# Order of the near rows, the sums and the first chunk's near step in a pairwise-feature tower

**Profiler page.** How to read it: one execution, slowest core, us unless ns; L and a number is a source line. 1 busy time by engine, 2 the same in 40 slices (tenths; PEclk the granted TensorE clock), 3 DMA queues, 4 the chain that set the end, 5 groups by cost and what they waited for, 6 DMA issues and landing times.

```text
span 476.4 us, 10424 instructions
## 1 busy us (share of the span) xinstructions
PE 404.4 (85%) x4156; PEld 386.3 (81%) x4156; DVE 278.6 (58%) x548; ACT 140.5 (29%) x350; POOL 230.2 (48%) x238
## 2 busy tenths in 40 slices
PE   0842996889869997899969996999799996989987
PEld 0732986779869997899959996999799996989986
DVE  1758994489826772578545882677257845473120
ACT  3140024322213324333403521332433341242321
POOL 6777777777777773777177726775000000000000
PEclk9957698789879999899989998999989998999999
DMA  5946891897045631664055604562164305630000
GB/s 163 253 100 172 226 230 48 211 243 168 8 112 146 170 85 34 187 160 126 3 145 165 193 8 108 151 171 81 40 181 127 107 6 149 184 114 13 3 0 2
DMA packets 45418, 57.07 MB, mean 120 GB/s; under 512 B 9758, under 2 KB 23129, under 8 KB 45114
## 3 DMA queue, kind: packets, MB, share of 16 engines
q1 hardware_dynamic: 37076, 53.19, 39.0%
q0 software_dynamic: 7488, 1.93, 3.8%
q10 hardware_dynamic: 806, 1.28, 1.0%
HBM read 13.70 MB, written 0.00 MB: 29 GB/s over the span
## 4 chain that ended last, share of the span: by engine, by line
PE 69%; issue 9%; DMA 6%; DVE 5%; SPq 5%; POOL 4%; ACT 1%; ACTq 0%; DVEq 0%
PE acc L753 32%; PE top_ps L813 13%; PE wide L796 5%; POOL rows_sb L391 4%; DMA b_sb<-s_sb 4%; PE wide L730 3%; SPq L286 3%; PE top_ps L837 3%; PE wide L772 2%; PE xg_ps L813 2%; PE wide L879 2%; PE top_ps L827 2%; DVE z_sb L513 2%; PE xg_ps L783 2%; DMA a_sb<-s_sb 1%
## 5 line engine op out<-in xcount | busy, mean ns | idle before, releaser
L391 POOL DMA_INDIRECT rows_sb<-in_tbl,ids_sb x234 | 230.0, 983 | 100.2 <-issue 70.1
L753 PE MATMUL acc<-w_sb,z_sb 128*128 128x128 f32 x1536 | 214.7, 292 | 39.5 <-issue 30.7
L753 PEld LDWEIGHTS acc<-w_sb,z_sb 128*128 128x128 f32 x1536 | 198.8, 206 | 44.1 <-issue 42.3
L651 ACT COPY g_sb<-wide 128x320 f32<-128x320 f32 x124 | 89.7, 730 | 232.7 <-PE wide L796 232.7
L513 DVE TENSOR_TENSOR z_sb<-b_sb,a_sb 117x512 f32<-117x512 f32 x192 | 122.7, 688 | 5.4 <-DMA a_sb<-s_sb 3.6
L813 PE MATMUL top_ps<-g_sb,w_sb 128*128 128x128 f32 x546 | 73.6, 280 | 1.6 <-ACT y_sb L671 1.6
L813 PEld LDWEIGHTS top_ps<-g_sb,w_sb 128*128 128x128 f32 x546 | 66.8, 194 | 2.9 <-ACT y_sb L671 1.8
L481 DVE TENSOR_TENSOR near_sb<-s_sb,a_sb 78x512 f32<-78x512 f32 x32 | 22.1, 691 | 73.6 <-DMA z_sb<-near_sb 71.6
L642 ACT COPY left_sb<-wide 128x128 f32<-128x128 f32 x128 | 41.4, 326 | 18.5 <-PE wide L772 18.5
L796 PE MATMUL wide<-xd_sb,x1g_sb 32*128 32x80 f32 x1024 | 35.7, 278 | 4.2 <-DVE x1g_sb L499 4.2
L796 PEld LDWEIGHTS wide<-xd_sb,x1g_sb 32*128 32x128 f32 x1024 | 33.8, 198 | 5.2 <-DVE x1g_sb L499 4.9
(11 more groups left out here) (88 smaller groups left out, 260.6 us busy)
## 6 DMA issues: line engine op xcount, KB each, us to landing
b_sb<-s_sb SPq DMA_DIRECT2D x95, 234.0 KB
a_sb<-s_sb SPq DMA_DIRECT2D x179, 78.0 KB
z_sb<-near_sb SPq DMA_DIRECT2D x32, 132.0 KB
rows_sb<-in_tbl,ids_sb POOLq DMA_INDIRECT x234, 4.9
small_ids_sb<-in_small_ids SPq DMA_DIRECT2D x2, 1152.0 KB, 7.5
hot_ids_sb<-in_hot_ids SPq DMA_DIRECT2D x5, 384.0 KB
w_sb<-in_w SPq DMA_DIRECT2D x2, 640.0 KB
wt_sb<-in_wt SPq DMA_DIRECT2D x2, 512.0 KB, 5.0
```

Source lines behind the costliest of these rows:

```text
L391: nc.gpsimd.indirect_dma_start(rows_sb[:, u, f * DIM:(f + 1) * DIM], None, tables[f], bass.IndirectOffsetOnAxis(ap=ids_sb[:, t, f:f + 1], ...
L651: nc.scalar.copy(kept_samples(c - 1)[:, r], summed(r)).then_inc(g_ready, 1)
L753: last = nc.tensor.matmul(acc[c % 2][:, g * OUT:(g + 1) * OUT], z_sb[:, slot, g * 128:(g + 1) * 128], w0_sb[:, s, :], start=(s == 0 and g ...
```

**Timings so far.**

| | before |
|---|---|
| time, median of 3 runs | 477.39 us (473.45 to 478.39) |
| time of the profiled execution | 478.29 us |
| its span in the trace | 476.4 us |
| TensorE matmuls, busy | 404.4 us (85%) |
| TensorE weight loads, busy | 386.3 us (81%) |
| VectorE, busy | 278.6 us (58%) |
| ScalarE, busy | 140.5 us (29%) |
| GpSimd, busy | 230.2 us (48%) |
| mean granted TensorE clock | 0.931 |
| chain that ended last | TensorE 69%, "issue" 9%, DMA 6% |

**Computes.**

```python
e = stack([tbl_f[ids[:, f]] for f in range(39)], axis=1)         # 1024 x 39 x 16
X0 = Xi = e
for W in (W0, W1):                                               # 39*39 x 128, 39*128 x 128
    z = einsum('bmd,bnd->bdmn', X0, Xi).reshape(B, 16, -1)
    Xi = einsum('bdp,po->bod', z, W); res.append(Xi)
h = concatenate([concatenate(res, axis=1).sum(-1), dense_ctx], axis=1)   # 1024 x 272
h = maximum(h @ W_top1 + b_top1, 0); h = maximum(h @ W_top2 + b_top2, 0)
y = h @ W_top3
```

**Change tried.** SyncE issues the near rows of the chunk before (`load_extra(c - 1)`) at the head of a chunk, before the wait for the tile's rows and the turned loads. VectorE does `keep_x1g(c - 2)` before the near products and squares of chunk c. The first chunk does not copy its near rows: TensorE multiplies them out of `near_sb` in a step of its own (`first_near`) with an extra slice of weights, the chunk's other steps use 117 rows, and its squares come behind the second product. TensorE does the leftover step and the pair sums behind a chunk's first weight step instead of its second. Further edits, left out here, make `w0_other` the same shape as `w0_sb`, add the semaphore, and put the near pairs' weights (W0 at both orders, as for the other steps) into the new slice on the host.

```diff
@@ -116,7 +116,7 @@
             return ctx.enter_context(nc.semaphore(name))
 
 
-        w0_sb = sbuf("w0_sb", [128, STEPS + 1, OUT])
+        w0_sb = sbuf("w0_sb", [128, STEPS + 2, OUT])
         w1_sb = sbuf("w1_sb", [OUT, FIELDS, OUT])
         wt1_sb = sbuf("wt1_sb", [128, 2, H1])
         wt2_sb = sbuf("wt2_sb", [128, H1 // 128, H2])
@@ -329,22 +330,20 @@
             def chunk(t, q):
 
                 c = CHUNKS * t + q
+                if c > 1:
+                    load_extra(c - 1)
                 if q == 0:
                     sp.wait_ge(s_ready, 4 * (t + 1))
                 wait(sp, z_ready, STEPS * (c - 1))
                 for j in range(len(TURNS)):
                     if c or j == 2:
                         load_turned(sp, t, q, 0, j)
-                if c > 1:
-                    load_extra(c - 1)
                 for shift in SHIFTS[1:]:
                     if c or shift != FIRST_BY_ACT:
                         load_shifted(sp, t, q, shift)
                 for j in range(len(TURNS)):
                     if c >= CHUNKS or c == j == 0:
                         load_turned(sp, t, q, 1, j)
-                if c == 0:
-                    load_extra(0)
 
             def load_extra(c):
 
@@ -476,8 +475,10 @@
 
                 c = CHUNKS * t + q
                 dve.wait_ge(a_in[q % 2][0], 16 * len(TURNS) * (c // 2 + 1))
-                if c:
-                    dve.wait_ge(extra_in[(c - 1) % 2], 16 * ((c - 1) // 2 + 1))
+                if c == 1:
+                    dve.wait_ge(first_near_done, 1)
+                elif c:
+                    dve.wait_ge(extra_in[(c - 1) % 2], 16 * (c // 2))
                 nc.vector.tensor_tensor(near_sb[:, :], rows_of_x(t, q, 0, NEAR), a_sb[0:NEAR, q % 2, 0, :], ALU.mult
                                         ).then_inc(near_ready, 1)
 
@@ -533,12 +534,15 @@
             def chunk(t, q):
 
                 c = CHUNKS * t + q
-                near_products(t, q)
-                squares(t, q)
                 if c >= 2:
                     keep_x1g(c - 2)
+                near_products(t, q)
+                if c:
+                    squares(t, q)
                 for s in range(STEPS):
                     product(t, q, s)
+                    if c == 0 and s == 1:
+                        squares(t, q)
                     if s == DIAGONAL_AT and q % 2:
                         diagonals(c - 1)
                     if (q, s) == ADD_AT and t >= 2:
@@ -740,19 +744,29 @@
                     pe.wait_ge(left_ready, PARTS * (CHUNKS * (t - 1) + 2) + n + 1)
                     turn_rows(t, n)
 
+            def first_near():
+
+                pe.wait_ge(near_ready, 1)
+                pe.wait_ge(block_masked, banks + next_banks.index(acc[0]) + 1)
+                for g in range(GROUPS):
+                    last = nc.tensor.matmul(acc[0][:, g * OUT:(g + 1) * OUT], near_sb[:, g * 128:(g + 1) * 128],
+                                            w0_sb[0:NEAR, STEPS + 1, :], start=(g == 0), stop=False)
+                last.then_inc(first_near_done, 1)
+
             def weigh(c, s):
 
                 pe.wait_ge(z_ready, STEPS * c + s + 1)
                 if s == 0:
-                    pe.wait_ge(extra_in[c % 2], 16 * (c // 2 + 1))
+                    wait(pe, extra_in[c % 2], 16 * ((c + 1) // 2))
                     wait(pe, x1g_ready, c - 1)
-                    if c < 2:
+                    if c == 1:
                         pe.wait_ge(block_masked, banks + next_banks.index(acc[c]) + 1)
                 slot = c % 2 * STEPS + s
+                rows = slice(0, 128 if c else STACK)
                 for g in range(GROUPS):
                     last = nc.tensor.matmul(acc[c % 2][:, g * OUT:(g + 1) * OUT],
-                                            z_sb[:, slot, g * 128:(g + 1) * 128], w0_sb[:, s, :],
-                                            start=(s == 0 and g == 0),
+                                            z_sb[rows, slot, g * 128:(g + 1) * 128], w0_sb[rows, s, :],
+                                            start=(c > 0 and s == 0 and g == 0),
                                             stop=(s == STEPS - 1 and g == GROUPS - 1))
                 last.then_inc(w0_done, 1)
 
@@ -905,11 +919,10 @@
                 c = CHUNKS * t + q
                 for s in range(STEPS):
                     weigh(c, s)
-                    if s == 1:
+                    if s == 0:
                         left_over(c)
                         if c:
                             pair_sums(c - 1)
-                    if s == 0:
                         if q % 2 == 0:
                             turn_x(t, q)
                     if t + 1 < TILES:
@@ -937,6 +950,7 @@
                 pick_blocks(1, k, next_banks[k])
             pe.wait_ge(w0_folded, 1)
             pe.wait_ge(mask_set, 2 * GROUPS)
+            first_near()
             for t, q in every_chunk:
                 chunk(t, q)
 
```

More of the change, by code:

```diff
@@ L171, in build @@
             early_hot = early_sbuf("early_hot", [128, small * TILE])
-            w0_other = early_sbuf("w0_other", [128, STEPS + 1, OUT])
+            w0_other = early_sbuf("w0_other", [128, STEPS + 2, OUT])
         b_sb = sbuf("b_sb", [STACK, 2, len(SHIFTS) - 1, COLS])
@@ L223, in build @@
         near_ready = sem("near_ready")
+        first_near_done = sem("first_near_done")
         extra_in = [sem("extra_in_even"), sem("extra_in_odd")]
@@ L1006 @@
     left = np.concatenate([w0[m[:LEFT], m[:LEFT]], np.zeros((PART - LEFT, OUT), np.float32)])
+    first_near, first_near_nm = np.zeros((2, 128, OUT), np.float32)
+    for k in range(LEFT, NEAR):
+        a, b = near[k]
+        first_near[k] = w0[a, b]
+        if a != b:
+            first_near_nm[k] = w0[b, a]
     wt1 = np.asarray(inputs["W_top1"])
@@ L1017 @@
         "in_hot_ids": ids[2 * TILE:, :HOT].reshape(TILES - 2, TILE, HOT).transpose(0, 2, 1).reshape(TILES - 2, -1),
-        "in_w0_mn": np.concatenate([np.stack([w0[a, b] for a, b in pairs])] + [left] * GROUPS),
-        "in_w0_nm": np.concatenate([np.stack([w0[b, a] if a != b else none for a, b in pairs]), np.zeros((128, OUT), np.float32)]),
+        "in_w0_mn": np.concatenate([np.stack([w0[a, b] for a, b in pairs])] + [left] * GROUPS + [first_near]),
+        "in_w0_nm": np.concatenate([np.stack([w0[b, a] if a != b else none for a, b in pairs]), np.zeros((128, OUT), np.float32), first_near_nm]),
         "in_w1": np.asarray(inputs["L0_rec_W1"]).reshape(FIELDS, OUT, OUT)[order].reshape(FIELDS * OUT, OUT),
```

**Forecast.** The prediction took TensorE to bound the kernel, busy 404.4 of 476.4 us. Savings of 30.7, 11 and 4 us make 46, with 4 given back: 477.4 - 46 + 4 is about 435 us, range 426 to 454 us.

**Effect.** New time over old: 0.9203, so faster.

| | before | after |
|---|---|---|
| time, median of 3 runs | 477.39 us (473.45 to 478.39) | 438.29 us (437.88 to 439.16) |
| span of the profiled execution | 476.4 us | 436.4 us |
| TensorE matmuls, busy | 404.4 us (85%) | 391.8 us (90%) |
| VectorE, busy | 278.6 us (58%) | 281.2 us (64%) |
| mean granted TensorE clock | 0.931 | 0.953 |

The ratio is 0.9203 (95% interval 0.9119 to 0.9287): 39 us less. TensorE's work is the same but for four matmuls (eight instructions), so the 40.0 us between the two spans have two parts. Its idle time falls from 476.4 - 404.4 = 72.0 us to 436.4 - 391.8 = 44.6 us, which is 27.4 us less, and its busy time falls by 12.6 us.

A forecast was written before the change was run, and what follows sets the result against it.

The forecast's parts named there:

- the idle stretches at the tile turns: TensorE's eight waits ahead of the weight step (L753), 30.7 us in all, were to go.
- early near rows are all it takes to free TensorE: At a tile turn, SyncE issuing near rows before the new tile's wait lands them before TensorE asks, removing 30.7 us of idling.
- the six marked turns: Tile turns on TensorE where the prediction counted a slow start after the idling, about 6 x 1.85 = 11 us.
- the slow start behind each stall: After a turn's idling, 16 TensorE matmuls take 3.64 us against 1.79 us; losing this saves about 11 us over six turns.
- Each turn's price: A tile turn costs TensorE 4.26 us of idling and then 1.85 us of slow start.
- the start gives about 9 us: Savings at the kernel's start: 4 us of the first near wait, plus what six turns at 4.26 us leave of 30.7 us.
- the first near wait: TensorE's wait for the first near transfer, 8.7 us, of which half, 4 us, was counted as saved.
- 4 us are given back in the steady part: Pair sums lose one weight step of cover, and the new tile's work has one TensorE chunk to be ready: 4 us lost.
- near rows at the head of SyncE's queue hold back every load: Rival: near rows waiting for VectorE make shifted rows 1.5 us late in 32 chunks, 48 us; about 482 us; slower: 0.03.

**Why the prediction was right in size, and half wrong in its reason.**

The main cause: at each tile turn two waits held TensorE side by side, and the change takes away both. SyncE issued the near rows of a tile's last chunk only behind its wait for the next tile and three loads of it. VectorE added up the chunk before (`keep_x1g`, which the pair sums need) only behind a near product that waits for those same loads. Put on the kernel before, SyncE's new order alone gave a ratio of 0.983 (0.96 in the fastest of four runs that lay 15.6 us apart), VectorE's alone 0.9947, both together 0.9185, which is all of the whole change's 0.9203. Were the two independent, they would give 0.983 x 0.9947 = 0.978, or 0.95 by that fastest run.

- **That the idle stretches at the tile turns would go: right.** The prediction counted 30.7 us of idling ahead of the weight step. After the change 7.8 us are left, all of it before 107 us. From 135 to 360 us TensorE is busy in 45.0 of every 45.0 us.
- **That early near rows are all it takes to free TensorE: wrong.** This is the step that failed. The prediction put the whole of the idling down to SyncE's late near rows, and took the wait that the profile named for the only one at the turn. With VectorE's order put back in the changed kernel the near rows were in time, the pair sums stood for `x1g_sb` for 37.1 us in all, and the time was 482.75 us. In the trace before, only the later of the two waits was named at the six marked turns (the 4.2 us that TensorE did wait for `x1g_sb` all lie before 125 us); the other was hidden in its shadow. It could have been read there: the sums sit behind the near product in VectorE's queue, and that product started at 192.08 us, when the stall ended, with the sums only at 193.93 us. The prediction named no term for VectorE's new order, and without it SyncE's is worth 1.7%, or 4% by its fastest run. That the idling went as forecast is owed to the change making both moves, not to the reason given.
- **That the slow start behind each stall goes too: right.** It was put at 1.85 us for each of six turns, 11 us. The busy time of TensorE fell by 12.6 us for nearly the same matmuls. In the trace before, the granted clock was 1.00 (2.4 GHz) ahead of a stall at 291 us, 0.53 (almost all at 1.2 GHz) in the 3.6 us behind it, and then 1.00 again; after the change it is 1.00 across the turn at 180 us. The Trainium skill ("TensorE: Matmul & The Clock Gate", Part 1, What's actually happening) says that the array's clock is halved when it has been idle and restored by work; the trace agrees, with 0.53 behind 4.2 us of idling.
- **Each turn's price, 4.26 + 1.85 = 6.1 us: right.** From the first pick of tile 2's rows on TensorE to the end the kernel before took 476.4 - 111.6 = 364.8 us, and the changed one 436.4 - 108.8 = 327.6 us. That is 37.2 us in six turns, 6.2 us each.
- **That the start gives about 9 us (4 of the first near wait, and what six turns at 4.26 us leave of the 30.7 us): too high.** Up to that same pick the kernel gained 111.6 - 108.8 = 2.8 us. The first wait for near rows fell from 8.7 to 3.1 us. But TensorE came to tile 1's rows at 74.87 us instead of 73.68, and a new wait of 5.86 us appeared at 93.14 us. The two orders alone, without the new first step and the earlier pair sums, took 436.44 us, so these two bring nothing here.
- **That 4 us are given back in the steady part: too careful.** TensorE has no gap there, so nothing was given back. The two misses, of some 6 us and 4 us, pull in opposite directions, so it is partly luck that the forecast of 435 us stood only 3.3 us below the 438.29 us measured.
- **That near rows at the head of SyncE's queue hold back every load, for some 48 us: not seen.** (435 + 48 is 483 us, not the 482 us of that rival.) VectorE's waits for the shifted rows are 7.5 us in all from 75 to 430 us, the longest 1.1 us, and none of them reaches TensorE from 135 to 360 us. The Trainium skill ("DMA: Bandwidth & Descriptors", Rules for kernel authors) advises issuing a DMA early and waiting for it late; the trace agrees where it can show it, with the near rows issued at 168.6 us, 11.8 us before the chunk that needs them begins.

What stays open: with either order put back, the rest of the change made the kernel slower than before (482.75 us with VectorE's old order and 485.90 us with SyncE's, against 475.53 us for the kernel before in the same set of runs), and slower than the same single order on the kernel before (468.27 and 473.73 us against 477.02 us). The difference between those pairs is the first chunk's step and the earlier pair sums, which cost nothing where no stall is left.

The traces show where that time goes. With VectorE's order new and SyncE's old, TensorE was idle for 68.8 us in the changed kernel and for 70.4 us in the kernel before, so the stalls cost about the same; but it was busy for 415.1 us against 400.6 us. At a turn of the first, the granted clock was 0.50 (1.2 GHz) in the whole 7.8 us behind the stall that ended at 246 us; at a turn of the second it was 0.55 in the 3.6 us behind the stall that ended at 238.5 us, and 1.00 after that. In a slow stretch of the first, 32 pair sums took 1.85 us, against 1.03 us in an unstalled turn. Whether the earlier place of the pair sums is what makes the slow stretch longer is not shown, for no run had that place alone.

**What to carry to other kernels.**

When a stall ends, look at what else became ready only at that moment: a view of waits names the last one, and a second that is nearly as late shows only once the first is gone. Before pricing the removal of a wait, follow each of the next few instructions of the stalled engine back through its producers' queues, above all where one producer waits in order behind a load of the next stage. Test such a change with each half alone: here the halves give 1.7% (4% in the fastest run) and 0.5%, and the whole gives 8%.

**What the runs showed of the hardware.**

A stall of one length did not always cost the same. With VectorE's order put back in the changed kernel, TensorE stood 3.29 us at the turn at 200 us, and the granted clock was 0.50 (1.2 GHz) in the 3.9 us behind it; at the turn at 303 us of the same run it stood 3.29 us again, and the clock was 0.71 in the 3.9 us behind it. With SyncE's order alone on the kernel before, TensorE stood 2.37 us at the turn at 184 us in the fastest of four runs, and the clock stayed 1.00 (2.4 GHz) in the 2.3 us behind it. That run took 456.89 us at a mean clock of 0.966. The three others, of the same program, took 465.77 to 472.52 us at 0.920 to 0.945; they have no trace, so where they lost the time is not shown.

With no stall left at the turns, the runs of the changed kernel lie within 1.3 us, where those of the kernel before lie within 4.9 us. But stalls need not bring a spread: with SyncE's order put back in the changed kernel, TensorE stood about 4.2 us or more at each of seven turns, and four runs lie within 0.3 us. What the change is shown to take away is the slow stretch itself: at 1.85 us a turn, six turns make an estimated 11 us of the 12.6 us by which TensorE's busy time fell.
